# Spare TensorE matmuls in the front of a fused attention and mixture-of-experts block: 28 places with 56, in place of seven with 18

**Profile.** How to read it: one execution, slowest core, us unless ns; L and a number is a source line. 1 busy time by engine, 2 the same in 40 slices (tenths; PEclk the granted TensorE clock), 3 DMA queues, 4 the chain that set the end, 5 groups by cost and what they waited for, 6 DMA issues and landing times.

```text
span 242.9 us, 4647 instructions
## 1 busy us (share of the span) xinstructions
PE 223.9 (92%) x1563; PEld 131.1 (54%) x1563; DVE 170.1 (70%) x464; ACT 152.1 (63%) x304; POOL 97.6 (40%) x96
## 2 busy tenths in 40 slices
PE   7788979797999878998999999999999999999994
PEld 5667757555787556746565443443334364545443
DVE  2998876999899999998989997372613864033223
ACT  4786997699445595739654925484288091953740
POOL 4000138679302771455643627404820613034241
PEclk9999997999799999999999999999999999999999
DMA  7671000000000000090000086059000047690003
GB/s 186 147 269 55 0 3 0 0 3 0 4 1 0 3 0 3 15 242 10 1 3 0 5 198 152 1 132 221 1 0 0 3 112 155 180 202 0 0 3 66
DMA packets 15239, 14.42 MB, mean 59 GB/s; under 512 B 8528, under 2 KB 13680, under 8 KB 15088
## 3 DMA queue, kind: packets, MB, share of 16 engines
q1 hardware_dynamic: 14240, 13.56, 22.1%
q10 hardware_dynamic: 976, 0.57, 0.8%
HBM read 12.87 MB, written 1.25 MB: 58 GB/s over the span
## 4 chain that ended last, share of the span: by engine, by line
PE 74%; ACT 10%; DVE 8%; issue 4%; DMA 2%; SPq 1%; ACTq 0%; DVEq 0%
PE ps L1284 25%; PE ps L1271 25%; PE ps L1165 3%; PE ps L1176 2%; ACT L544 2%; DMA arena<-in_x_b 2%; PE ps L1189 2%; DVE arena L836 2%; PE ps L1067 2%; PE ps L1099 2%; PE ps L1046 2%; PE ps L1142 1%; PE ps L1057 1%; PE ps L1008 1%; PE ps L1135 1%
## 5 line engine op out<-in xcount | busy, mean ns | idle before, releaser
L705 ACT ACTIVATE arena<-ps,cols 128x768 f32<-128x768 f32 (+1 forms) x80 | 73.2, 990 | 36.4 <-PE ps L1271 31.0
L1271 PE MATMUL ps<-xt,w 64*128 64x384 f32 (+1 forms) x320 | 64.0, 539 | 0.5 <-issue 0.5
L531 POOL TENSOR_TENSOR acc<-acc,scaled 128x384 f32<-128x384 f32 (+1 forms) x34 | 38.0, 1117 | 65.0 <-DVE scaled L980 63.8
L1284 PE MATMUL ps<-arena,w 128*64 128x384 f32 (+1 forms) x320 | 61.3, 533 | 0.0
L980 DVE SCALAR_TENSOR_TENSOR scaled<-ps,b_col,wide 128x384 f32<-128x384 f32 (+1 forms) x34 | 22.4, 669 | 40.0 <-PE ps L1284 38.0
L1271 PEld LDWEIGHTS ps<-xt,w 64*128 64x128 f32 x320 | 29.7, 186 | 27.8 <-issue 14.0
L1284 PEld LDWEIGHTS ps<-arena,w 128*64 128x64 f32 x320 | 21.8, 137 | 35.1 <-issue 29.4
L492 POOL TENSOR_TENSOR rstd<-vare,minus_half 128x6 f32<-128x6 f32 (+1 forms) x15 | 23.8, 1588 | 33.9 <-DVE vare L765 33.8
L519 POOL TENSOR_TENSOR cum<-cum,turn_n 128x544 f32<-128x544 f32 x8 | 11.1, 1389 | 12.6 <-DVE cum L873 12.6
L544 ACT ACT_TABLE_LOAD x9 | 11.5, 1283 | 1.8 <-PEq L1368 1.7
L732 DVE SCALAR_TENSOR_TENSOR arena<-arena,cols 128x108 f32<-128x108 f32 (+1 forms) x36 | 9.2, 311 | 4.8 <-ACT arena L558 4.5
(11 more groups left out here) (166 smaller groups left out, 370.0 us busy)
## 6 DMA issues: line engine op xcount, KB each, us to landing
wide<-rows_of SPq DMA_DIRECT2D x24, 192.0 KB, 4.2
wide<-rows_of SPq DMA_DIRECT2D x16, 256.0 KB, 5.9
w<-in_w SPq DMA_DIRECT2D x1, 1024.0 KB, 5.1
h0s<-in_txt SPq DMA_DIRECT2D x1, 512.0 KB, 5.5
w<-in_w SPq DMA_DIRECT2D x1, 512.0 KB, 6.0
out<-res SPq DMA_DIRECT2D x4, 128.0 KB, 2.8
out<-res SPq DMA_DIRECT2D x5, 96.0 KB, 2.0
arena<-in_x_a SPq DMA_DIRECT2D x2, 144.0 KB, 3.7
```

Source lines behind the costliest of these rows:

```text
L531: pool.tensor_tensor(acc[:, g % 2, 0:128 * GW[g]], acc[:, g % 2, 0:128 * GW[g]], scaled[:, i % 2, 0:128 * GW[g]], ALU.add).then_inc(S["acc ...
L705: act.activation(hidden_e[:, i % HIDDEN, 0:2 * n].rearrange("p (h t) -> p h t", h=2), ps[:, b:b + 2, 0:n], ACT.Gelu, bias=col("b1", 2 * e ...
L1271: ins = pe.matmul(ps[:, bank("expert", i) + h, 0:n], w1[r, c:c + 128], xt[r, GC[g]:GC[g] + n], start=True, stop=True)
L1284: ins = pe.matmul(ps[64 * h:64 * h + 64, bank("expert_out", i), 0:n], w2[:, 2 * (i % E) + j, :], hidden_e[:, (2 * i + j) % HIDDEN, n * h:n ...
```

**Old kernel.**

| what | value |
|---|---|
| median of three runs | 243.28 us (242.9 to 243.34) |
| the profiled execution's own time; its span in the trace | 244.75 us; 242.9 us |
| busy: TensorE, VectorE, ScalarE, GpSimd | 223.9, 170.1, 152.1, 97.6 us |
| mean granted TensorE clock | 0.986 of full speed |
| chain that ended last, by engine | PE 74%, ACT 10%, DVE 8%, issue 4%, DMA 2% |
| TensorE's waits from 0 to 110 us, the longest groups | `probs_t` for VectorE's division 2.5 us in 3; `hidden` for VectorE's `vc` 1.8 us in 1 |

**Task.**

```python
h = tok(x)            # 2x2 convolution, Q, K, V, softmax(Q K^T / 8) V, output projection
h = concatenate([h, txt], axis=1)                    # 144 + 128 = 272 tokens of 64 features
h = h + attn(layernorm(h))
#   pos: cumsum(value * cos p), cumsum(value * sin p), read back with cos p, sin p
#   content: tanh MLPs give key and query phases; cumsum over tokens of cos/sin(key) * value,
#            read back with cos/sin(query); two gates mix both; layernorm; Wo
h = h + ffn(layernorm(h))
#   top-2 of 8 experts by gate logits; out = sum_e w[:, e] * (gelu(x W1[e] + b1[e]) W2[e] + b2[e])
```

**Patch.**

```diff
-qk:0 qk:1 val:0 scores:0 val:1 qk:2 val:2 scores:1 qk:3 spare:2 scores:2 probs_t:0 spare:3 scores:3 probs_t:1
-spare:3 mix:0 mix:1 val:3 probs_t:2 spare:3 qk:4 probs_t:3 qk:5 h0_t:0 scores:4 qk:6 mix:2 mix:3 spare:3
-scores:5 qk:7 spare:2 ln2_w:0 h0_t:1 probs_t:4 scores:6 probs_t:5 xn_t:0 val:4 val:5 val:6 scores:7 values:0
-mix:4 mix:5 spare:2 h0_t:2 val:7 xn_t:1 probs_t:6 values:1 probs_t:7 hidden:0 hidden:1 hidden:2 phases:0
-phases:1 mix:6 mix:7 phases:2 mix_gate:0 h0_t:3 h0_t:4 xn_t:2 mix_gate:1 gate_z:0 bias_t:0 content:0 content:1
-content:2 hidden:3 hidden:4 memory:0 memory:1 mix_gate:2 phases:3 phases:4 values:2 recall:0 recall:1 xn_t:3
-combine:0 xn_t:4 content:3 content:4 content:5 norm_s:0 content:6 content:7 values:3 attn_out:0 gate_z:1
...
+qk:0 qk:1 val:0 spare:1 scores:0 spare:1 val:1 qk:2 val:2 spare:1 scores:1 spare:1 qk:3 spare:4 scores:2
+probs_t:0 spare:5 scores:3 probs_t:1 spare:5 mix:0 mix:1 spare:1 val:3 probs_t:2 spare:4 qk:4 probs_t:3 qk:5
+h0_t:0 spare:1 scores:4 spare:1 qk:6 mix:2 mix:3 spare:4 scores:5 spare:1 qk:7 spare:3 ln2_w:0 h0_t:1 probs_t:4
+spare:3 scores:6 probs_t:5 xn_t:0 val:4 val:5 val:6 spare:1 scores:7 spare:1 values:0 mix:4 mix:5 spare:4 h0_t:2
+val:7 xn_t:1 probs_t:6 values:1 probs_t:7 spare:1 hidden:0 hidden:1 hidden:2 spare:1 phases:0 spare:2 phases:1
+mix:6 mix:7 phases:2 spare:1 mix_gate:0 h0_t:3 h0_t:4 xn_t:2 spare:1 mix_gate:1 gate_z:0 bias_t:0 content:0
+content:1 content:2 spare:1 hidden:3 hidden:4 memory:0 memory:1 spare:1 mix_gate:2 phases:3 phases:4 spare:1
+values:2 recall:0 recall:1 spare:3 xn_t:3 combine:0 xn_t:4 content:3 content:4 spare:2 content:5 norm_s:0
...
```

More of the change, by code:

```diff
@@ L142 @@
-content:2 hidden:3 hidden:4 memory:0 memory:1 mix_gate:2 phases:3 phases:4 values:2 recall:0 recall:1 xn_t:3
-combine:0 xn_t:4 content:3 content:4 content:5 norm_s:0 content:6 content:7 values:3 attn_out:0 gate_z:1
-gate_z:2 mix_gate:3 hidden:5 hidden:6 hidden:7 phases:5 phases:6 memory:2 memory:3 phases:7 recall:2 xn2_t:0
-values:4 mix_gate:4 route:0 gate_z:3 values:5 logit_t:0 expert:0 expert:1 recall:3 memory:4 memory:5 memory:6
-recall:4 values:6 expert:2 expert:3 combine:1 weights_t:0 recall:5 recall:6 expert:4 expert:5 norm_s:1 combine:2
@@ new lines @@
+content:1 content:2 spare:1 hidden:3 hidden:4 memory:0 memory:1 spare:1 mix_gate:2 phases:3 phases:4 spare:1
+values:2 recall:0 recall:1 spare:3 xn_t:3 combine:0 xn_t:4 content:3 content:4 spare:2 content:5 norm_s:0
+content:6 content:7 values:3 attn_out:0 gate_z:1 gate_z:2 mix_gate:3 hidden:5 hidden:6 hidden:7 phases:5
+phases:6 memory:2 memory:3 phases:7 recall:2 xn2_t:0 values:4 mix_gate:4 route:0 gate_z:3 values:5 logit_t:0
+expert:0 expert:1 recall:3 memory:4 memory:5 memory:6 recall:4 values:6 expert:2 expert:3 combine:1 weights_t:0
@@ new lines @@
+recall:5 recall:6 expert:4 expert:5 norm_s:1 combine:2 expert:6 expert:7 expert_out:0 expert_out:1 expert_out:2
+norm_s:2 attn_out:1 attn_out:2 expert:8 expert:9 expert:10 memory:7 expert:11 expert:12 expert:13 expert:14
+expert_out:3 expert_out:4 expert_out:5 xn2_t:1 xn2_t:2 values:7 combine:3 gate_z:4 route:1 route:2 expert:15
+expert:16 expert:17 logit_t:1 logit_t:2 norm_s:3 recall:7 expert_out:6 expert_out:7 expert:18 expert:19
+expert:20 expert:21 weights_t:1 attn_out:3 expert:22 expert:23 expert:24 combine:4 expert_out:8 expert_out:9
@@ new lines @@
+expert_out:10 expert_out:11 expert:25 expert:26 expert:27 expert:28 expert:29 norm_s:4 expert_out:12
+expert_out:13 weights_t:2 attn_out:4 finish:0 expert:30 expert:31 expert:32 expert:33 expert:34 expert:35
+expert:36 expert:37 expert_out:14 expert_out:15 expert_out:16 expert_out:17 expert_out:18 expert:38 expert:39
+expert:40 expert:41 expert:42 expert_out:19 xn2_t:3 xn2_t:4 expert:43 route:3 route:4 expert:44 expert:45
+expert:46 expert:47 logit_t:3 expert_out:20 expert_out:21 expert_out:22 expert_out:23 logit_t:4 weights_t:3
@@ new lines @@
+expert:48 expert:49 expert:50 expert:51 expert:52 expert:53 expert:54 expert:55 weights_t:4 finish:1 finish:2
+expert_out:24 expert_out:25 expert_out:26 expert_out:27 expert:56 expert:57 expert:58 expert:59 expert:60
+expert:61 expert:62 expert:63 expert:64 expert_out:28 expert_out:29 expert:65 expert:66 expert:67 expert_out:30
+expert_out:31 expert_out:32 expert_out:33 expert:68 expert:69 expert:70 expert:71 expert:72 expert:73 expert:74
+expert:75 expert_out:34 expert_out:35 expert:76 expert:77 expert:78 expert:79 expert_out:36 expert_out:37
@@ L162 @@
+expert_out:38 expert_out:39 finish:3 finish:4
 """),
```

**Outcome.** Change in run time: +1.5%.

The change makes the kernel slower: 246.47 us (246.34 to 246.75) against 243.09 us (242.66 to 243.34), 3.4 us by the medians. The ratio of the executions is 1.0154 with a 95% interval of 1.012 to 1.0187, a little more than the quotient of the two medians (1.0139); the interval stands for 2.9 to 4.5 us. The traced execution has a span of 244.7 us and a granted clock of 1.000; all four timed executions of the change lie within 0.41 us and show a clock of 1.0.

What follows compares the result with a forecast made beforehand. TensorE was taken as often the engine waited for from about 14 to 25 us, ScalarE as pacing 25 to 34 us. Terms 1.9 + 1.2 - 1.2 + 0.3 = +2.2 us gave 245.4 us, range 242.7 to 247.6.

Steps and rivals of the forecast that it cites:

- A spare costs 0.24 us: Three spare matmuls from 23.36 to 24.08 us took 0.72 us, so the 38 added ones make 9.1 us of TensorE work.
- About 1.9 us by 25 us: Front up to 25 us: eight added spares ahead of `qk:4` 1.9 us, three single ones 0.3, less 0.3 slack at third `scores`.
- 0.3 us for three single spares before 14 us: Start of the front, before 14 us: three added single spares lengthen the path by perhaps 0.3 us.
- ScalarE's fixed stretch from 25 to 34 us: From 25 to 34 us ScalarE sets the pace and hides the added spares there; no cost counted.
- 1.2 us for five spares from 34 to 40 us near the last `scores`: Five more spares near the path to the last `scores`, for which VectorE waited 1.86 us, add 1.2 us.
- 0.3 us net for six late spares: Six spares ahead of `values:2`, `xn_t:3` and `content:5` add some 0.3 us net.
- A gain of 1.2 us by the clock: Clock of 0.52 from 38 to 40 us: keeping it up gives back up to 1.7 us, counted as 1.2.
- the second would stay: Clock fall near 61 us probably stays: the 1.8 us wait of `hidden` is for a bank, where no spare can run.
- The way to the other side: Both clock falls vanish (3.4 us back), VectorE and ScalarE hide most spares: about 242.2 us; faster by over 0.2% given 0.19.

**Why the prediction was right, and where its steps were off.**

It forecast 245.4 us, slower by about 2.2 us (its base of 243.28 us and 2.2 make 245.5); measured were 246.47 us, slower by 3.4 us and inside its range of 242.7 to 247.6 us. The direction and the main step held. Several terms were mis-sized: the 12 added spares up to the fifth `qk`, near 25 us, cost 2.4 to 2.5 us where it had 1.9, the 19 from there to 61 us 0.6 where it had 1.2, the last seven 1.5 where it had 0.3, and the clock gave back about 1.4 where it had 1.2. That the sum missed by no more than 1.2 us is in part luck, as the over-sized term and the two under-sized ones cancelled in part.

**The main cause: the added spares are TensorE work on the path, because a spare runs only after its bank is free.** At the fourth `scores` TensorE waits 0.73 us for ScalarE's copy with three spares, 0.74 us with five and 0.74 us with none; the spares start when that wait ends and push back a stage whose data is there. At equal clock all 38 added ones cost about 4.8 us: the span of the change is 244.7 us, and the unchanged kernel's is 239.9 us, the median of the 11 of its 36 later executions that show the change's clock of 1.000. The traces agree: 241.1 us for the unchanged kernel traced once more, less 1.4 us for its one fall of the clock, leaves 239.7. The remaining 1.4 us to the measured 3.4 is what the clock gave back: the four unchanged executions of the comparison took 242.66 to 243.34 us, times that go with a clock of 0.991 to 0.993 in the later ones. Their own clocks are not known, so this share is inferred.

**A spare costs 0.24 us, the prediction said.** That held: seven spares taken out between 62 and 75 us shortened the span by 1.5 us net of a difference at the start, 0.22 us each.

**About 1.9 us by 25 us, the prediction said, with 0.3 us for three single spares before 14 us.** The cause was right, the size too small. With only the spares up to the fifth `qk` changed (12 more), that `qk` came 2.55 us later than in the unchanged kernel, after 0.19 us of difference at the first `scores` is taken off. There are four single ones, not three. The first stood ahead of a wait for ScalarE's copy, of which 0.89 us were left behind it, and cost nothing; the others stood in no wait, and by the fourth `qk` they had cost 0.8 us (14.38 against 13.38 us, less 0.19), where 0.3 us had been allowed.

**ScalarE's fixed stretch from 25 to 34 us hides the spares in it, the prediction said.** That held for them: at the fifth `probs_t`, near 37 us, the change stands 2.93 us behind the unchanged kernel and the one with the early spares alone 2.73, and these two already differed by 0.2 us at the first `scores`. The early delay passes through this stretch unchanged.

**1.2 us for five spares from 34 to 40 us near the last `scores`, the prediction said.** Over-sized: the row maximum of the last `scores` comes at 42.30 us in the change and at 41.52 us with the early spares alone, 0.6 us later once the 0.2 us are taken off. Nine more added spares between 42 and 61 us have no term in the sum. They and those before them made the fourth `hidden` 2.3 us later (61.07 against 58.58 us, less 0.2). Then the fifth `hidden`, which with the early spares alone waits 1.76 us for VectorE to free a `content` bank, had no wait left, and `memory` behind it starts only 0.5 us later (62.36 against 61.63 us, less 0.2). Some 0.6 us of all of it reached the end: the change without its last seven spares has a span of 243.0 us, the kernel with the early ones alone 242.4, both at a clock of 1.000. The forecast named that wait, but not as one that takes spares up.

**0.3 us net for six late spares, the prediction said, with no reason given.** This step failed: there are seven, and they cost 1.5 us. VectorE is busy there, for 18.2 of the 20 us from 60 to 80 us in the trace of before, but it is not behind TensorE; it waited 1.19 us for `combine` with these spares and 0.20 us without. An engine that already waits 0.2 us for TensorE at a stage cannot hide more work on TensorE ahead of it.

**A gain of 1.2 us by the clock, from the first fall alone; the second would stay because no spare can run in a wait for a bank.** About the right amount, by luck, as the reason was wrong in part. The first fall alone did cost 1.6 us at the row maximum of the last `scores` (40.49 us with it, 38.78 without in the second trace of the same list, less 0.1 of difference at the start), but the second did not stay. The traced executions with late spares, and the one with the early ones alone, had a clock of 1.000 throughout. The wait behind which the second fall came was not filled; TensorE came to it later, by which time the bank was free. With the early spares alone that wait stood, at 1.76 us, and the traced execution had no fall all the same. And the falls of before were read as part of every execution, while each comes in some only: of two traces of the same list one has falls at 36 and 60 us, the other only the second, and 11 of 36 executions show a clock of 1.000. Nor does any part of the added spares by itself keep the clock up: two of four executions with the early ones alone and one of four with the late ones alone show clocks of 0.991 to 0.993; of four with all of them, and four with all but the last seven, none does.

**The way to the other side: no falls at all, 3.4 us back, most spares hidden.** Its first half came about; it was worth less than half of that, since the executions of before in the comparison took near 243 us, not the 244.75 us of the traced one with its two falls. Its second half did not: 38 spares of 0.24 us are 9.1 us, of which about 4.8 were on the path.

**What to carry to other kernels.**

Behind the wait for its own bank a filler matmul leaves that wait as it was, and where the stage's data is already there, it delays the stage by its full length. Ahead of a wait for data, in a bank that was already free, one cost nothing: it was added ahead of the first `scores`, and behind it TensorE still waited 0.89 us. A kernel with all its fillers moved to such places was not run. Count what filler costs on the chain (0.24 us each here) against what a fall of the clock costs (1.1 us by the spans, 1.4 us in one pair of traces), and read both from more than one execution: with no filler, with 18 and with 56 the medians were 243.57 us (ten executions), 242.62 us (36 later ones of the list of before) and 246.47 us (four). As far as four executions show it, the 56 bought steadiness: 0.41 us between the shortest and the longest, against 5.0 us with 18 and 5.3 us with none.

**What the runs showed of the hardware.**

A fall of the clock to 0.50, the 1.2 GHz level, came in some executions of one and the same kernel and not in others. With the list of before one trace has falls at 36 and at 60 us and another only the second, at 59 us; 11 of 36 executions have none by their mean clock of 1.000. Without spares the clock was down for about 10 us between 20 and 40 us. The same `memory` matmuls took 3.65 us in the fall at 59 us and 1.98 us in the trace of the change, at a clock of 1.00. The Trainium skill's page "TensorE: Matmul & The Clock Gate", section "What's actually happening", says that the clock goes by how busy TensorE has been of late, and that the watch on it runs free of the kernel's start, so that one kernel shows different numbers of slow matmuls from run to run. The traces of before agree that the number differs, with mean clocks of 0.986 and 0.993.

Each of the traced falls came behind or in a stretch in which TensorE was partly idle. Idle time alone did not bring one. With the list of before TensorE was busy for 5.92 of the 8 us from 28 to 36 us in the trace where the clock then fell, and for 5.90 of the same 8 us in the one where it stayed at 1.00. And with the early spares alone a single wait of 1.76 us passed at a clock of 1.00, and in the list of before a wait of 1.78 us was followed by a fall within 1 us.
